# Projecting k in column quarters from raw ctx beside q, spreading it by on-chip transfers, rounding x later and issuing scores earlier

## The chip, the cores and the metric

The kernel runs on one core of one Trainium2 chip. The metric is device time in microseconds (us) of one execution; a number given as the time of a kernel is the median of its runs.

## The reference, cut to what matters

Two attention layers run one after the other on x and ctx, both 16 x 256 x 512 f32 (batch, channels, positions). Layer 0 has no softmax, so its product over positions can be taken in another order; layer 1 has one.

```python
# layer 0, x_2 = ctx
g_x = conv(g_w, g_b, x_2).T ; theta_x = conv(theta_w, theta_b, x).T ; phi_x = conv(phi_w, phi_b, x_2)
y = (theta_x @ phi_x / 512) @ g_x
x1 = batch_norm(conv(w_w, w_b, y)) + x
# layer 1, x2 = ctx, D = 32
q = einsum('bcn,dc->bnd', x1, Wq) + bq
k = einsum('bcn,dc->bdn', x2, Wk) + bk[:, None]
v = einsum('bcn,dc->bdn', x2, Wv) + bv[:, None]
attn = softmax(einsum('bnd,bdm->bnm', q, k), axis=2)
out = einsum('bcm,bnm->bcn', v, attn) + x1
```

## The kernel before, in words

Each batch is tiled as 2 channel tiles of 128 by 512 positions (`CK` = 2, `NT` = 4 position tiles of 128). Most large products are made with rounded operands (fp32r): each operand is a high part plus a low part, and three of the four cross products are summed (`split_product`). So every such operand costs a rounding (a copy or cast that writes the high part) and a subtraction (the low part). Small products (M, t1, the transposes, q) use plain f32.

The order of work is written out by hand for each engine. `run_slots` issues slot -1 (layer 0 of batch 0), slots 0 and 1, a loop of six trips with two slots each (2 to 13), slot 14, and slot 15 (layer 1 only). Slot b holds layer 1 of batch b and layer 0 of batch a = b + 1. In a looped slot TensorE's order was: scores of b; the products pgv0 and pgv1 of a (phi, g and v together, one position tile each); k of a; pgv2, pgv3; the 16 transposes of the probabilities of b; theta; M = g phi^T (`product_mt`); then, mixed with the attention steps of b (12 for channel half 0, 12 for half 1): t1, wy0, wy1 (from which DVE makes x1 of a), and q of a after the second step of half 1.

PSUM has eight banks: `s_ps` 0 to 3 (scores, then transposed probabilities; q in `s_ps[2]`), `pv_ps` 0 and 1 (attention output; k shares `pv_ps[0]`), and two ring banks used in turn by pgv0 to pgv3, theta, M, t1, wy0, wy1. `project_pgv` for tile j >= 2 waits until DVE has read tile j - 2 from the same ring bank (`pgv_saved`, line 475).

k before: Wk^T is repeated four times along the output columns, so that one product gives k on all four groups of 32 partitions (128 x 512), which the scores need because they run as four row groups of 32. It takes six matmuls of 512 columns (two channel tiles by three cross products). ScalarE writes `k_h` (line 284), DVE `k_l` (line 481).

q: eight f32 matmuls of 128 columns, four column groups of 32 by two channel tiles (line 719); a trace shows 16 PE entries for it. ScalarE writes `q_h` (line 323), DVE `q_l` (line 487); the scores (line 731) wait for `q_l`.

VectorE (DVE) at the end of a looped slot: theta_l, the ctx rounding of batch b + 2 (`split_high`, line 390), t1_l (line 494), the x rounding of batch b + 2 (`split_x_high`, line 396), x1 in two halves (`save_x1`, line 503), out half 0 (line 511), q_l, out half 1; then the four row maxima of the next slot's scores (line 459). GpSimd makes ctx_l (line 245) after the ctx rounding and x_l (line 251) after the x rounding. SyncE (SP) issues the loads of ctx and x for batch b + 2 and the two stores of a batch, each behind a wait, in one queue:

```python
sp.wait_ge(ctx_h_done, count(b, 1, 1))
sp.wait_ge(ctx_l_done, count(b, 1, 1))
sp.dma_start(ctx_sb[p][:], ctx_rows[n + 2])
sp.wait_ge(x1_saved, count(b, CK, CK))
sp.dma_start(x_sb[p][:], x_rows[n + 2])
```

## Time and profile before

| what | value |
|---|---|
| median of 3 runs | 353.46 us (353.31 to 353.72) |
| the profiled execution's own time | 353.79 us |
| its span, first to last instruction | 352.0 us |
| TensorE busy (matmul), share of the span | 336.2 us, 96% |
| VectorE busy | 261.6 us, 74% |
| ScalarE busy | 160.7 us, 46% |
| GpSimd busy | 75.6 us, 21% |
| granted TensorE clock | 1.000 |
| HBM traffic | 26.4 MB, mean 75 GB/s |

The span is what the profile sees; the execution's own time lies 1.79 us above it. "Busy" for TensorE includes time in which pipelined matmuls overlap, so the distance between the starts of two neighbouring matmuls is the cost of one, not its duration. A wait is given with the engine and line that ended it.

### The profile page before, as it was taken

To read this page: it belongs to the slowest core of one execution; us is meant where nothing else is said; L and a number is where in the kernel's file an instruction comes from. 1 tells how busy PE (TensorE), PEld (TensorE's weight loads), DVE (VectorE), ACT (ScalarE), POOL (GpSimd) and SP (SyncE) were. 2 spreads that over 40 slices of the span, in tenths; PEclk is the share of its full clock that TensorE was granted. 3 is DMA by queue.
4 is the path that set the end of the run, shared out by engine and by line. 5 is a ranking of instruction groups with operands and counts; after the bars stand their busy time and mean duration, and the time that the engine had idled before them with its cause. 6 is when DMAs were issued, how large, how long until landed. Compare 5 with 4: busy or idle time off the path is not lost.

```text
span 352.0 us, 5600 instructions
## 1 busy us (share of the span) xinstructions
PE 336.2 (96%) x1943; PEld 259.0 (74%) x1943; DVE 261.6 (74%) x501; ACT 160.7 (46%) x372; POOL 75.6 (21%) x36
## 2 busy tenths in 40 slices
PE   7998999999999999999999999999999999999996
PEld 2666778686877868687786877868687786867854
DVE  4867778686886878688677867868688687868673
ACT  4247264360825427073461816436082542806440
POOL 1250503205050220504013050320505022050000
PEclk9999999999999999999999999999999999999999
DMA  7410040310404022040401304031040502200012
GB/s 271 158 61 1 30 152 0 114 66 32 149 1 179 0 93 86 30 149 0 178 0 60 119 30 149 0 128 50 30 149 0 179 0 86 92 32 30 0 39 82
DMA packets 14025, 26.45 MB, mean 75 GB/s; under 512 B 1216, under 2 KB 1216, under 8 KB 14016
## 3 DMA queue, kind: packets, MB, share of 16 engines
q1 hardware_dynamic: 13872, 26.32, 20.7%
q8 instruction: 6, 0.10, 0.1%
q10 hardware_dynamic: 144, 0.01, 0.0%
q14 instruction: 3, 0.02, 0.0%
HBM read 17.93 MB, written 8.39 MB: 75 GB/s over the span
## 4 chain that ended last, share of the span: by engine, by line
PE 77%; DVE 12%; issue 5%; ACT 4%; DMA 1%; DVEq 0%
PE ring_ps L646 32%; PE pv_ps L772 18%; PE s_ps L739 7%; PE pv_ps L646 6%; DVE x L503 5%; PE s_ps L731 4%; DVE x_h L396 4%; PE ring_ps L691 4%; PE s_ps L719 3%; PE ring_ps L700 2%; ACT t_h L318 2%; ACT probs L294 1%; DMA ctx_sb<-ctx_dram 1%; DVE ctx_l L440 1%; ACT probs L299 0%
## 5 line engine op out<-in xcount | busy, mean ns | idle before, releaser
L245 POOL TENSOR_TENSOR ctx_l<-ctx_sb,ctx_h 128x1024 fp32r<-128x1024 f32 x15 | 36.0, 2398 | 219.6 <-DVE ctx_h L390 219.6
L294 ACT ACTIVATE probs<-s_ps,negmax 128x512 f32<-128x512 f32 x64 | 44.3, 697 | 57.6 <-DVE negmax L459 57.6
L772 PE MATMUL pv_ps<-pt_l,v_h 128*128 128x512 f32 x128 | 54.9, 429 | 0.1
L772 PE MATMUL pv_ps<-pt_h,v_h 128*128 128x512 f32 x128 | 52.1, 407 | 0.4 <-ACT pt_h L305 0.4
L772 PE MATMUL pv_ps<-pt_h,v_l 128*128 128x512 f32 x128 | 50.8, 397 | 0.0
L511 DVE SCALAR_TENSOR_TENSOR out_sb<-pv_ps,vec,x 128x512 f32<-128x512 f32 x32 | 23.8, 744 | 27.5 <-PE pv_ps L772 27.5
L646 PE MATMUL ring_ps<-pgv_wh,ctx_h 128*128 128x512 f32 x128 | 42.1, 410 | 1.7 <-ACT pgv_wh L279 1.0
L459 DVE TENSOR_REDUCE negmax<-s_ps 128x1 f32<-128x512 f32 x64 | 39.8, 683 | 3.9 <-PE s_ps L731 2.0
L474 DVE TENSOR_TENSOR phig<-ring_ps,pack_a 128x256 f32<-128x256 f32 x64 | 27.0, 422 | 20.3 <-ACT v_h L289 20.2
L251 POOL TENSOR_TENSOR x_l<-x_sb,x_h 128x1024 fp32r<-128x1024 f32 x16 | 38.1, 2383 | 13.3 <-DVE x_h L396 13.3
L646 PE MATMUL ring_ps<-pgv_wl,ctx_h 128*128 128x512 f32 x128 | 40.3, 396 | 0.3 <-DVE pgv_wl L443 0.3
L646 PE MATMUL ring_ps<-pgv_wh,ctx_l 128*128 128x512 f32 x128 | 40.3, 395 | 0.0
L517 DVE TENSOR_TENSOR pt_l<-s_ps,pt_h 128x512 fp32r<-128x512 f32 x62 | 38.4, 679 | 0.5 <-ACT pt_h L305 0.5
L323 ACT ACTIVATE q_h<-s_ps,vec 128x128 fp32r<-128x128 f32 x16 | 5.9, 368 | 65.5 <-PE s_ps L719 65.5
L305 ACT CAST pt_h<-s_ps 128x512 fp32r<-128x512 f32 x62 | 31.9, 602 | 1.1 <-PE s_ps L739 0.2
L646 PEld LDWEIGHTS ring_ps<-pgv_wh,ctx_h 128*128 128x128 f32 x128 | 22.6, 188 | 12.8 <-issue 5.7
L289 ACT CAST v_h<-ring_ps 128x256 fp32r<-128x256 f32 x64 | 24.0, 374 | 16.2 <-PE ring_ps L646 14.7
L739 PE MATMUL s_ps<-pack_a,probs 128*128 128x128 f32 x248 | 30.2, 273 | 1.0 <-ACT probs L299 1.0
L772 PEld LDWEIGHTS pv_ps<-pt_l,v_h 128*128 128x128 f32 x128 | 24.0, 188 | 8.8 <-issue 3.1
L739 PEld LDWEIGHTS s_ps<-pack_a,probs 128*128 128x128 f32 x248 | 28.1, 142 | 2.9 <-DVE probs L467 1.1
L646 PEld LDWEIGHTS ring_ps<-pgv_wl,ctx_h 128*128 128x128 f32 x128 | 24.0, 188 | 6.4 <-DVE pgv_wl L443 0.8
L646 PEld LDWEIGHTS ring_ps<-pgv_wh,ctx_l 128*128 128x128 f32 x128 | 24.0, 188 | 6.0 <-issue 0.3
(88 smaller groups left out, 533.2 us busy)
## 6 DMA issues: line engine op xcount, KB each, us to landing
ctx_sb<-ctx_dram SPq DMA_DIRECT2D x16, 512.0 KB, 3.5
x_sb<-x_dram SPq DMA_DIRECT2D x16, 512.0 KB, 4.3
out_dram<-out_sb SPq DMA_DIRECT2D x32, 256.0 KB, 2.0
pgv_raw<-w_pgv_dram SPq DMA_DIRECT2D x1, 512.0 KB, 5.0
pack_a<-w_pack_a_dram SPq DMA_DIRECT2D x1, 320.0 KB, 5.3
pack_b<-w_pack_b_dram SPq DMA_DIRECT2D x1, 288.0 KB, 6.4
vec<-vectors_dram ACTq DMA_DIRECT2D x1, 7.5 KB, 2.8
```

The costliest lines, as they stand in the source:

```text
L245: nc.gpsimd.tensor_tensor(ctx_l[b.parity][:], ctx_sb[b.parity][:], ctx_h[b.parity][:].bitcast(F32), ALU.subtract).then_inc(ctx_l_done, 1)
L251: nc.gpsimd.tensor_tensor(x_l[:], x_sb[a.parity][:], x_h[:].bitcast(F32), ALU.subtract).then_inc(x_l_done, 1)
L289: nc.scalar.copy(v_h[a.parity][:, j, :], bank(a, f"pgv{j}")[:, PG:]).then_inc(vh_saved, 1)
L294: nc.scalar.activation(probs[:, j, :], s_ps[j][:], ACT.Exp, bias=negmax[:, j:j + 1], accum_out=rowsum[:, j:j + 1]).then_inc(exp_done, 1)
L305: nc.scalar.copy(pt_h[:, i, :], pt_bank(i, last_batch)[:]).then_inc(pth_saved, 1)
L459: nc.vector.tensor_reduce(negmax[:, j:j + 1], s_ps[j][:], AX_X, ALU.max, negate=True).then_inc(negmax_done, 1)
L474: nc.vector.tensor_tensor(phig[:, j, :], src[:, 0:PG], bpg, ALU.add)
L511: nc.vector.scalar_tensor_tensor(out_sb[b.parity][:, c, :], pv_ps[c][:], vec[:, COL_BV + c:COL_BV + c + 1], x1[b.parity][:, c, :], ALU.add ...
L517: nc.vector.tensor_tensor(pt_l[:, i, :], pt_bank(i, last_batch)[:], pt_h[:, i, :].bitcast(F32), ALU.subtract).then_inc(ptl_saved, 1)
L646: last = nc.tensor.matmul(dst, stationary[i], moving[j], start=(n == 0 and m == 0), stop=(n == 2 and m == len(pairs) - 1))
L739: return nc.tensor.transpose(pt_bank(i, last_batch)[:, j * P:(j + 1) * P], probs[:, j, i * P:(i + 1) * P], ident)
L772: last = nc.tensor.matmul(pv_ps[c][:], v[p][:, i, c * P:(c + 1) * P], pt[:, i, :], start=(step == 0), stop=(step == 3 * NT - 1))
```

## The change

k of a batch is now made like q: eight plain f32 matmuls of 128 columns straight from the loaded ctx, column group g holding position quarter g of k. The result, 128 x 128, is rounded and split (`k_parts`) and then copied by 16 DMAs of 32 partitions each from `k_parts` to `k_all`, where each of the four groups of 32 partitions holds all of k (`spread_k`, issued by SP). k of batch b + 2 is made in slot b, right before q of b + 1, in the bank `s_ps[3]`. The x rounding goes behind x1, out half 0 and q_l. The scores of a are issued at the end of slot b, before the last four steps of attention half 1, which become the first work of slot b + 1. M is now made after the transposes. DVE rounds no Wk at the start.

```diff
-        k_ps = pv_ps[0]
-        q_ps = s_ps[2]
+        q_ps, k_ps = s_ps[2], s_ps[3]
...
+            def spread_k(a):
+
+                p = a.parity
+                sp.wait_ge(kl_saved, count(a, 1, 1))
+                for part in range(REP):
+                    for group in range(REP):
+                        sp.dma_start(k_all[p][group * D:(group + 1) * D, :, part * P:(part + 1) * P].bitcast(F32),
+                                     k_parts[p][part * D:(part + 1) * D].bitcast(F32)).then_inc(k_spread[p], 16)
...
             def slot(b, layer0, layer1):
...
                 if not layer1:
+                    spread_k(b.plus(1))
+                    spread_k(b.plus(2))
                     return
...
+                    sp.wait_ge(k_ready, count(b, 1, 1))
...
-                for c in range(CK):
-                    sp.wait_ge(out_saved, count(b, CK, c + 1))
-                    sp.dma_start(out_rows[n, c], out_sb[p][:, c, :]).then_inc(stored[p], 16)
+                store(b, 0)
+                if is_at_most(b, B - 3):
+                    spread_k(b.plus(2))
+                store(b, 1)
...
             def finish(a, b):
 
-                if is_at_most(b, B - 3):
-                    split_x_high(b.plus(2))
                 for c in range(CK):
                     save_x1(a, c)
...
                 else:
+                    save_k_low(a.plus(1))
                     save_out(b, 0)
                     save_q_low(a)
+                    split_x_high(b.plus(2))
...
+                first = 2 if is_second(a) else 0
+                for j in range(NT):
+                    row_max(b, j)
+                if is_at_least(b, 1):
+                    if first == 0 and layer0:
+                        save_pgv(a, 0)
+                    save_out(b.plus(-1), 1)
+                    if layer0:
+                        save_pgv(a, 1)
...
             def project_k(a):
-                p = a.parity
-                pe.wait_ge(ctx_l_done, count(a, 1, 1))
-                if is_at_least(a, 2):
-                    pe.wait_ge(out_saved, count(a.plus(-2), CK, 1))
-                elif is_at_least(a, 1):
+
+                pe.wait_ge(ctx_h_done, count(a, 1, 1))
+                if is_at_most(a, 0):
+                    pe.wait_ge(pack_a_loaded, 16)
+                elif is_at_least(a, 2):
+                    pe.wait_ge(ptl_saved, count(a.plus(-2), NT, NT))
+                else:
                     pe.wait_ge(kl_saved, count(a.plus(-1), 1, 1))
-                if is_at_most(a, 0):
-                    pe.wait_ge(weights_split, 5)
-                split_product(k_ps[:], [((wk_h[:, kk, :], wk_l[:, kk, :]), (ctx_h[p][:, kk, :], ctx_l[p][:, kk, :]))
-                                        for kk in range(CK)]).then_inc(k_ready, 1)
+                for kk in range(CK):
+                    for g in range(NT):
+                        last = nc.tensor.matmul(k_ps[g * D:(g + 1) * D, 0:P], wk[:, kk, :],
+                                                ctx_sb[a.parity][:, kk, g * P:(g + 1) * P],
+                                                start=(kk == 0), stop=(kk == CK - 1), tile_position=(0, g * D))
+                last.then_inc(k_ready, 1)
...
             def scores(b):
 
-                pe.wait_ge(kl_saved, count(b, 1, 1))
+                pe.wait_ge(k_spread[b.parity], (b.pair + 1) * SPREAD)
                 pe.wait_ge(ql_saved, count(b, 1, 1))
+                if is_at_most(b, B - 2):
+                    pe.wait_ge(kl_saved, count(b.plus(1), 1, 1))
```

How the order moves, on TensorE at the end of slot 0 (the looped slots are alike). Line 719 (710 in the changed kernel) is q, line 648 is k, line 772 (762) an attention step, line 731 (724) the scores, line 646 (633) pgv. Before:

```order
L719 MATMUL s_ps<-x_1,pack_b 32x128 [waits ptl_saved,x1_saved]
L719 MATMUL s_ps<-x_1,pack_b 32x128 x7
...
L731 MATMUL s_ps<-k_h,q_h 128x512 [waits ql_saved,kl_saved]
L731 MATMUL s_ps<-k_h,q_h 128x512 x3
L731 MATMUL s_ps<-k_l,q_h 128x512 x4
L731 MATMUL s_ps<-k_h,q_l 128x512 x4
L646 MATMUL ring_ps<-pgv_wh,ctx_h 128x512 [waits x1_saved,ctx_l_done]
```

Now:

```order
L648 MATMUL s_ps<-ctx_sb,pack_a 32x128 [waits ptl_saved,ctx_h_done]
L648 MATMUL s_ps<-ctx_sb,pack_a 32x128 x7
L710 MATMUL s_ps<-x_1,pack_b 32x128 [waits ptl_saved,x1_saved]
L710 MATMUL s_ps<-x_1,pack_b 32x128 x7
...
L724 MATMUL s_ps<-k_all,q_h 128x512 [waits kl_saved,ql_saved,k_spread1]
L724 MATMUL s_ps<-k_all,q_h 128x512 x7
L724 MATMUL s_ps<-k_all,q_l 128x512 x4
L762 MATMUL pv_ps<-pt_l,v_h 128x512 [waits ptl_saved]
...
L633 MATMUL ring_ps<-pgv_wh,ctx_h 128x512 [waits x1_saved,ctx_l_done]
```

Between q and the scores stood ten attention steps; now six stand there, and four follow the scores.

On SP's queue from slot 0 on. Lines 227 and 230 (242 and 245 in the changed kernel) are the loads of ctx and x, line 233 (227) a store, line 222 the transfers of k. Before:

```order
L227 DMA ctx_sb<-ctx_dram 128x2x512 [waits ctx_l_part_done,ctx_l_done,ctx_h_done]
L230 DMA x_sb<-x_dram 128x2x512 [waits x1_saved]
L233 DMA out_dram<-out_sb 128x512 [waits out_saved] x2
L227 DMA ctx_sb<-ctx_dram 128x2x512 [waits ctx_l_done,ctx_h_done]
```

Now, from slot -1 on:

```order
L222 DMA k_all<-k_parts 32x2x128 [waits kl_saved]
L222 DMA k_all<-k_parts 32x2x128 x15
L222 DMA k_all<-k_parts 32x2x128 [waits kl_saved]
L222 DMA k_all<-k_parts 32x2x128 x15
L242 DMA ctx_sb<-ctx_dram 128x2x512 [waits k_ready,ctx_l_part_done,ctx_l_done,ctx_h_done]
L245 DMA x_sb<-x_dram 128x2x512 [waits x1_saved]
L227 DMA out_dram<-out_sb 128x512 [waits out_saved]
L222 DMA k_all<-k_parts 32x2x128 [waits kl_saved]
L222 DMA k_all<-k_parts 32x2x128 x15
L227 DMA out_dram<-out_sb 128x512 [waits out_saved]
L242 DMA ctx_sb<-ctx_dram 128x2x512 [waits k_ready,ctx_l_done,ctx_h_done]
```

Sixteen transfers now stand between a batch's two stores, and thirty-two ahead of the first load of slot 0.

## Rows read from the trace of the kernel before

**Rows 1.** The page: busy us by engine (share of the span), and TensorE's granted clock

```profile
PE 336.2 (96%) x1943; PEld 259.0 (74%) x1943; DVE 261.6 (74%) x501; ACT 160.7 (46%) x372; POOL 75.6 (21%) x36
...
PEclk9999999999999999999999999999999999999999
```

**Rows 2.** Timeline of PE: start us, us, engine, line; around q in a looped slot

```profile
145.02 0.39 PE L772 MATMUL pv_ps<-pt_h,v_l 128*128 128x512 f32 x1
145.94 0.64 PE L719 MATMUL s_ps<-x,pack_b 128*32 128x128 f32 x16 [0.53 <-DVE x L503]
146.51 0.50 PE L772 MATMUL pv_ps<-pt_l,v_h 128*128 128x512 f32 x1
```

**Rows 3.** Timeline of PE: around q in the first two-layer slot

```profile
41.10 0.40 PE L772 MATMUL pv_ps<-pt_h,v_l 128*128 128x512 f32 x1
41.42 0.64 PE L719 MATMUL s_ps<-x,pack_b 128*32 128x128 f32 x16
```

**Rows 4.** Timeline of PE: first product, k, and what follows k, looped slot

```profile
149.94 0.73 PE L646 MATMUL ring_ps<-pgv_wh,ctx_h 128*128 128x512 f32 x2
...
152.84 0.63 PE L646 MATMUL pv_ps<-ctx_h,wk_h 128*128 128x512 f32 x2
...
154.24 0.63 PE L646 MATMUL ring_ps<-pgv_wh,ctx_h 128*128 128x512 f32 x2
```

**Rows 5.** Timeline of PE: transposes, then theta, looped slot

```profile
157.04 1.91 PE L739 MATMUL s_ps<-pack_a,probs 128*128 128x128 f32 x16
158.70 0.71 PE L646 MATMUL ring_ps<-x_h,wtheta_h 128*128 128x512 f32 x2
159.25 0.63 PE L646 MATMUL ring_ps<-x_h,wtheta_l 128*128 128x512 f32 x2
```

**Rows 6.** Timeline of DVE: end of a looped slot; last line from the first slot

```profile
142.71 1.85 DVE L396 CAST x_h<-x_sb 128x1024 fp32r<-128x1024 f32 x1
144.48 1.40 DVE L503 SCALAR_TENSOR_TENSOR x<-ring_ps,bn_shift,x_sb 128x512 f32<-128x512 f32 x2
145.80 0.73 DVE L511 SCALAR_TENSOR_TENSOR out_sb<-pv_ps,vec,x 128x512 f32<-128x512 f32 x1
147.05 0.35 DVE L487 SCALAR_TENSOR_TENSOR q_l<-s_ps,vec,q_h 128x128 fp32r<-128x128 f32 x1 [0.51 <-ACT q_h L323]
...
38.79 0.69 DVE L396 CAST x_h<-x_sb 128x1024 fp32r<-128x1024 f32 x1
```

**Rows 7.** Timeline of ACT: v of the first and of the second product, looped slot

```profile
151.64 0.37 ACT L289 CAST v_h<-ring_ps 128x256 fp32r<-128x256 f32 x1
...
153.25 0.38 ACT L289 CAST v_h<-ring_ps 128x256 fp32r<-128x256 f32 x1
```

**Rows 8.** Timeline of DVE: last read of the second product's bank, looped slot

```profile
154.00 0.41 DVE L475 TENSOR_TENSOR v_l<-ring_ps,v_h 128x256 fp32r<-128x256 f32 x1
```

**Rows 9.** Timeline of SP's queue: DMA issues at the start

```profile
2.26 0.43 SPq L212 DMA_DIRECT2D x_sb<-x_dram  x1
2.74 0.63 SPq L213 DMA_DIRECT2D pack_b<-w_pack_b_dram  x1
3.40 0.47 SPq L214 DMA_DIRECT2D ctx_sb<-ctx_dram  x1
```

**Rows 10.** DMA issues of the page: KB each, median us from issue to landing

```profile
ctx_sb<-ctx_dram SPq DMA_DIRECT2D x16, 512.0 KB, 3.5
...
out_dram<-out_sb SPq DMA_DIRECT2D x32, 256.0 KB, 2.0
```

**Rows 11.** Timeline of PE: first k, first scores, first attention step, last q

```profile
17.32 0.71 PE L646 MATMUL pv_ps<-ctx_h,wk_h 128*128 128x512 f32 x2
...
26.72 0.51 PE L731 MATMUL s_ps<-k_h,q_h 32*128 32x512 f32 x4
...
35.83 0.48 PE L772 MATMUL pv_ps<-pt_h,v_h 128*128 128x512 f32 x1
...
332.77 0.65 PE L719 MATMUL s_ps<-x,pack_b 128*32 128x128 f32 x16
```

More of the change, by code:

```diff
@@ L138, in xattn_kernel @@
         q_l = sb("q_l", [P, P], F32R)
-        k_h = [sb(f"k_h{p}", [P, N], F32R) for p in range(2)]
-        k_l = [sb(f"k_l{p}", [P, N], F32R) for p in range(2)]
+        k_parts = [sb(f"k_parts{p}", [P, 2, P], F32R) for p in range(2)]
+        k_all = [sb(f"k_all{p}", [P, 2, N], F32R) for p in range(2)]
         negmax = sb("negmax", [P, NT])
@@ L154, in xattn_kernel @@
         stored = [sem(f"stored{p}") for p in range(2)]
+        k_spread = [sem(f"k_spread{p}") for p in range(2)]
+        SPREAD = 16 * REP * REP
         bn_steps, std_ready = sem("bn_steps"), sem("std_ready")
@@ L283, in save_k_high @@
                 act.wait_ge(k_ready, count(a, 1, 1))
[L284 removed]
+                nc.scalar.activation(k_parts[a.parity][:, 0], k_ps[:, 0:P], ACT.Identity,
                                      bias=vec[:, COL_BK:COL_BK + 1]).then_inc(kh_saved, 1)
@@ L378, in slot @@
+                        save_k_high(a.plus(1))
+                        save_q_high(a)
                 else:
@@ L609, in slot @@
+                    return
+                first = 2 if is_second(a) else 0
+                for j in range(NT):
[4 more added lines that the diff above has]
+                    save_out(b.plus(-1), 1)
+                    if layer0:
+                        save_pgv(a, 1)
+                if not layer0:
                     row_inverse(b, 0)
@@ L614, in slot @@
                     normalise(b, 3)
-                    save_out(b.plus(-1), 1)
                     save_pt_low(b, True)
@@ L618, in slot @@
                     save_out(b, 1)
+                    return
+                row_inverse(b, 0)
+                row_inverse(b, 1)
+                save_pgv(a, 2)
+                normalise(b, 0)
+                normalise(b, 1)
+                save_pgv(a, 3)
+                save_theta_low(a)
+                if is_last_but_one(b):
+                    save_pt_low(b, False, range(3))
+                    save_t1_low(a)
+                    save_pt_low(b, False, range(3, NT))
+                else:
+                    save_pt_low(b, False)
+                    split_high(b.plus(2))
+                    save_t1_low(a)
+                finish(a, b)
             run_slots(dve, slot)
@@ L724, in scores @@
             def scores(b):
-                pe.wait_ge(kl_saved, count(b, 1, 1))
+                pe.wait_ge(k_spread[b.parity], (b.pair + 1) * SPREAD)
                 pe.wait_ge(ql_saved, count(b, 1, 1))
-                for n, (q, k) in enumerate(((q_h, k_h), (q_h, k_l), (q_l, k_h))):
+                if is_at_most(b, B - 2):
+                    pe.wait_ge(kl_saved, count(b.plus(1), 1, 1))
+                for n, (q, k) in enumerate(((q_h, 0), (q_h, 1), (q_l, 0))):
                     for g in range(NT):
                         rows = slice(g * D, (g + 1) * D)
-                        done = nc.tensor.matmul(s_ps[g][:], q[rows, :], k[b.parity][rows, :], start=(n == 0),
+                        done = nc.tensor.matmul(s_ps[g][:], q[rows, :], k_all[b.parity][rows, k, :], start=(n == 0),
                                                 stop=(n == 2), tile_position=(g * D, 0))
@@ L761, in attend @@
                     i, n = divmod(step, 3)
-                    if step == 0:
-                        if c == 0 and is_at_most(b, B - 2):
-                            pe.wait_ge(kl_saved, count(b.plus(1), 1, 1))
-                        if is_at_least(b, 1):
-                            pe.wait_ge(out_saved, count(b.plus(-1), CK, c + 1))
+                    if step == 0 and is_at_least(b, 1):
+                        pe.wait_ge(out_saved, count(b.plus(-1), CK, c + 1))
                     if c == 0 and n == 0:
@@ L845, in slot @@
                     attend(b, 1, range(3 * NT))
+                    return
+                for j in range(2 if is_second(a) else 0, NT):
+                    project_pgv(a, j)
+                project_theta(a)
+                if is_last_but_one(b):
+                    product_mt(a)
+                    transpose_probs(b, False)
+                    product_t1(a)
+                    attend(b, 0, range(0, 4))
+                    product_wy(a, 0)
+                    product_wy(a, 1)
+                    attend(b, 0, range(4, 10))
+                    project_q(a)
+                    attend(b, 0, range(10, 3 * NT))
+                    attend(b, 1, range(0, 4))
+                    scores(a)
+                    attend(b, 1, range(4, 8))
+                else:
+                    transpose_probs(b, False)
+                    product_mt(a)
+                    attend(b, 0, range(0, 5))
+                    product_t1(a)
+                    attend(b, 0, range(5, 9))
+                    product_wy(a, 0)
+                    product_wy(a, 1)
+                    attend(b, 0, range(9, 3 * NT))
+                    attend(b, 1, range(0, 2))
+                    project_k(a.plus(1))
+                    project_q(a)
+                    attend(b, 1, range(2, 8))
+                    scores(a)
             run_slots(pe, slot)
```

161 lines of the change are left out of this document (32 added, 129 removed).

## The prediction

> **What bounds the kernel now.** I read the page first: TensorE is busy for 336.2 of 352.0 us, and its granted clock stands at 9 in every slice [rows 1]. So a change counts by what it takes from TensorE's order, or by a wait it makes or removes there. Then the timeline of TensorE. A matmul costs the distance between starts. q of slot 0 starts at 41.42, q of the slot five later at 145.94 [rows 2, 3]: (145.94 - 41.42) / 5 = 20.90 us a slot. Only one wait is left in a looped slot: between the last attention step and q, 0.92 us from start to start, where slot 0, without the wait, has 0.32 [rows 2, 3]. DVE's x1 (line 503) ends it, and DVE's timeline says why x1 is late: the x rounding stands ahead of it and takes 1.85 us [rows 6]. Matmuls apart, nothing else holds TensorE in a slot.
>
> **The change, per looped slot.**
> - k leaves its old place: 154.24 - 152.84 = **-1.40** [rows 4].
> - k comes back in q's form. q costs 146.51 - 145.94 = 0.57 [rows 2]; the shape is the same and k borders on q: **+0.57**.
> - x1 no longer stands behind the x rounding. It starts at 144.48 because the rounding ends there, although wy0 is about 0.9 us older by the 0.40 us that a product takes; and k now fills 0.57 us before q. The wait goes: 0.92 - 0.32 = **-0.60**.
> - M follows the transposes, plain f32 behind plain f32. One return to rounded operands disappears; it costs 0.55 against 0.46 us [rows 5]: **-0.09**.
> - The scores and four attention steps change places. Columns and changes of form stay: 0.
> - New waits. Without k between pgv1 and pgv3, the ring banks come free late. From pgv0's start (149.94) v of tile 0 comes at 1.70, of tile 1 at 3.31, and DVE lets go of tile 1's bank at 154.41, 4.47 after [rows 4, 7, 8]. The first pair after scores was about 0.1 slower, so 4.37. TensorE wants pgv3 at 3 x 1.40 = 4.20. The wait is 0.17, plus some 0.1 for a restart: **+0.30** with rounding up for tile 0's bank, which comes free just at 2.80. Ends: 0 (ScalarE earlier, since the maxima start earlier), and 0.6 (both banks late, with a restart each).
>
> Sum: -1.22, so 19.68 us a slot. Thirteen slots lie from q of slot 0 to q of slot 13: **-15.9**.
>
> What covers the rest. The x rounding moves to where GpSimd is idle, so I take 0.69 us as in slot 0, not 1.85 [rows 6]; the next row maxima still start on time. q_l has to be ready for the earlier scores. From k's start: k ends at 0.57, q at 1.14, six steps and a change of form end at 2.64. q_l followed q's end by 0.54 and takes 0.35 [rows 2, 6]. With k_l on the same pattern it ends at 1.46, then out 0.73, then q_l 0.35: 2.54. Scores are free of a wait by 0.1 us only.
>
> **SP's queue.** Issues follow each other at 0.48 and 0.66 us, durations 0.43 to 0.63 [rows 9]; these are bounds for one small transfer too, and a smaller one could be cheaper, which I cannot see. I take d = 0.45, next to the shortest duration, as each moves 32 KB against 288 to 512 KB. Sixteen are 7.2 us. Then come store 1, the next ctx load (3.5 us to landing [rows 10]) and the ctx rounding, which stands on DVE ahead of t1_l and x1. Once that load is late the slot is the length of this circle. Its fixed part: 5.5 us from the ctx rounding to store 0 (t1_l, wy, five attention steps, k, k_l, out; my estimate from the starts above), 0.5 each for two stores, 3.5 landing: 10.0 us. 10.0 + 7.2 = 17.2 against 19.68: hidden, with 2.5 us to spare, up to d = 0.605.
>
> **The start.** k of batch 0 starts at 17.32 [rows 11]; k_h and k_l behind it end near 18.8. Sixteen issues end at 26.0, and the last lands 2.0 later, as a store does [rows 10]: 28.0. TensorE could reach the first scores at 25.7, so it waits; before they stood at 26.72 [rows 11]: +1.3. In slot 0 attention began 9.11 after the scores (35.83 - 26.72). Now theta waits for DVE's tile 2, which stands behind the reciprocal of the fourth exponential, and M comes behind the transposes: I get 10.1. With k's 0.57 less the saved 0.32 in front of q: +0.2. **q of slot 0 comes 2.5 us later.** The load of ctx 2 goes out behind 32 transfers near 33.5 and lands at 37, before its rounding near 40.
>
> **The end.** From q of slot 13 to q of slot 14: -1.40 for k, +0.30 ring, +0.20 for M waiting on tile 3: **-0.9**. After the last q (332.77 [rows 11]) the scores stand 0.9 us earlier, but an output of 0.73 us comes ahead of the normalising: **-0.25**.
>
> **Sum:** 2.5 - 15.9 - 0.9 - 0.25 = -14.5. Span 352.0 - 14.5 = 337.5; the execution's own time lies 1.79 above, 339.3. The median of the runs was 0.33 below the profiled execution: **339.0 us**.
>
> **A rule that speaks against the change.** In the trace issues go out 0.5 us apart although one load takes 3.5 us to land [rows 9, 10]; so SP doesn't wait for a landing, and I charge sixteen transfers sixteen issues and one landing, 9.2 us. The Trainium skill, page "DMA: Bandwidth & Descriptors", section "Rules for kernel authors", advises to coalesce small transfers, because under 64 KB one pays mostly overhead. The fixed cost that its section "Anatomy of one DMA" gives for GpSimd's path is about 2.0 us; paid one by one that would be an estimated 32 us for sixteen.
>
> **The rivals.**
> - *A, no ring wait.* ScalarE's exponentials start some 0.9 us earlier relative to pgv0. For: v of tile 1 was queued behind them [rows 7]. Against: v of tile 0 still comes at pgv0's own pace. 13 x 0.3 less: **335**.
> - *B, small waits at tight places*: q_l (0.1 us to spare), both ring banks, t1_l behind four low parts and the ctx rounding. Each late by 0.1 to 0.2 plus a restart of 0.1: 0.3 to 0.6 a slot, **343 to 347**.
> - *C, the queue just decides*: d between 0.605 and 0.66. Time = 339 + 16 x 0.155 + 224 x (d - 0.605): 13 x 16 issues in the looped circle and 16 at the start, these late from 0.45 on. That is 341.5 to **354**.
> - *D, slower than before: the queue decides outright.* Same place, d above 0.66. 0.66 is the longest distance seen [rows 9]; in a loop each issue also meets the sequencer's fetches. At 0.70 the time is **363**. For: one of two distances seen is that long. Against: the durations of the other issues are 0.43 to 0.47.
> - *E, transfers one after another.* At 2.0 us each, the landing time of a store [rows 10], the circle is 42 us: **654**. Against: the issues in rows 9, four times closer than that. The page's rule above would make this case.
> - *F, it doesn't do what it says*: the four column groups of k don't run side by side. Sixteen entries at the transposes' distance, (158.70 - 157.04) / 16 = 0.104 [rows 5], cost 1.66, not 0.57: 14 x 1.09 more, **354**. Against: q, of the same form, takes 0.57.
>
> **How the numbers follow.** The execution's time is split so: forecast 0.54 (337 to 342); A 0.13; B 0.18; C 0.08; D 0.04; E 0.01; F 0.02. The likeliest case gives 339.0. The range of 8 in 10 takes the forecast, A and most of B: 334 to 347. A measurement of this kernel can tell 0.2%, some 0.7 us, from no change. Slower are D, E, F and the top of C: 0.07; same 0.01; faster 0.92.
>
> **What would show it.** In the changed profile: k as 16 entries in about 0.57 us right before q, with no wait on x1; slots of 19.7 us between q's; the x rounding at 0.69 us; a wait of 0.2 us in front of pgv3 ended by DVE's v_l; first scores near 28, ended by a DMA; spread issues 0.45 us apart, ctx rounding not waiting for a DMA. The forecast is wrong if the ctx rounding waits for its load in looped slots, if scores wait for q_l or the transfers there, or if the slot stays above 20.2 us.

## The result, and the profile after

The changed kernel takes **360.33 us** (median of four, 359.57 to 361.37) against 353.40 of the kernel before (353.31 to 353.72): ratio 1.0195, 95% interval 1.0172 to 1.0218. It is slower, by some 2%, and 21 us above the forecast of 339.0. The execution that was profiled took 360.86 us, its span is 359.1.

The page of the changed kernel: busy us by engine, the granted clock, the chain that ended last by engine, and two rows of the DMA issues (KB each, us from issue to landing).

```profile
PE 329.7 (92%) x2102; PEld 245.8 (68%) x2103; DVE 240.6 (67%) x499; ACT 154.9 (43%) x372; POOL 75.8 (21%) x36
...
PEclk9996999999999999999999999999999999999999
...
SPq 42%; PE 26%; DMA 15%; issue 8%; DVE 7%; ACT 2%; DVEq 0%
...
ctx_sb<-ctx_dram SPq DMA_DIRECT2D x16, 512.0 KB, 3.5
...
k_all<-k_parts SPq DMA_DIRECT2D x256, 32.0 KB, 1.9
```

TensorE is busy 6.5 us less than before, as it should be without the old k, yet its share falls from 96% to 92% [rows 1]: work went and waits came. The chain says where: 42% of it is SP's queue and 15% a DMA. Landing took what the prediction took, 3.5 us for ctx [rows 10], and 1.9 for a transfer of k.

**How the circle closes.** SP's queue in a looped slot (start us, us, engine, line; x16 is sixteen issues in one row):

```profile
155.17 0.37 SPq L227 DMA_DIRECT2D out_dram<-out_sb  x1
155.65 10.21 SPq L222 DMA_DIRECT2D k_all<-k_parts  x16
166.05 0.43 SPq L227 DMA_DIRECT2D out_dram<-out_sb  x1
167.10 0.41 SPq L242 DMA_DIRECT2D ctx_sb<-ctx_dram  x1
```

DVE beside it, from the slot's rounded low parts on. In brackets stands how long the engine was idle before, and what ended that:

```profile
144.84 2.47 DVE L524 TENSOR_TENSOR pt_l<-s_ps,pt_h 128x512 fp32r<-128x512 f32 x4
149.51 0.69 DVE L396 CAST ctx_h<-ctx_sb 128x1024 fp32r<-128x1024 f32 x1 [2.19 <-DMA ctx_sb<-ctx_dram]
150.12 0.42 DVE L501 TENSOR_TENSOR t_l<-ring_ps,t_h 128x256 fp32r<-128x256 f32 x1
...
154.26 0.74 DVE L518 SCALAR_TENSOR_TENSOR out_sb<-pv_ps,vec,x 128x512 f32<-128x512 f32 x1
```

And TensorE:

```profile
148.67 0.40 PE L633 MATMUL ring_ps<-theta_l,t_h 128*128 128x512 f32 x1
150.59 0.50 PE L633 MATMUL ring_ps<-theta_h,t_l 128*128 128x512 f32 x1 [1.53 <-DVE t_l L501]
...
152.88 0.64 PE L648 MATMUL s_ps<-ctx_sb,pack_a 128*32 128x128 f32 x16
153.34 0.62 PE L710 MATMUL s_ps<-x,pack_b 128*32 128x128 f32 x16
```

Read the three together. Output half 0 is saved at 154.26 + 0.74 = 155.00, its store goes out at 155.17, and the sixteen transfers of k hold the queue from 155.65 to 166.05: 10.40 us, **0.65 each**. Then store 1, then the load of ctx at 167.10. The load before that one, issued one slot earlier (145.28), is what the ctx rounding at 149.51 waited for: DVE had been idle for 2.19 us. DVE takes its work in order, so t_l stands behind that rounding at 150.12, and TensorE's product of theta_h and t_l waits 1.53 us for it. The circle's parts, from one ctx rounding to the next, in this slot and in the mean of the thirteen circles from slot 0 on:

| part | this slot | mean of 13 | forecast |
|---|---|---|---|
| ctx rounding (149.51) to store 0 (155.17) | 5.66 | 5.63 | 5.5 |
| store 0 to the first transfer | 0.48 | 0.49 | 0.5 |
| sixteen transfers | 10.40 | 10.46 | 7.2 |
| store 1 (166.05) to the load (167.10) | 1.05 | 0.86 | 0.5 |
| load to the next ctx rounding (170.49) | 3.39 | 3.68 | 3.5 |
| sum | 20.98 | **21.12** | 17.2 |

The stretch from store 1 to the load is 1.05 and 0.69 us by turns, and the load takes 3.24 to 4.23 us to the rounding. The slot read at q agrees. The last of the looped q's (that of slot 0 stands in the timeline of the start below):

```profile
321.81 0.62 PE L710 MATMUL s_ps<-x,pack_b 128*32 128x128 f32 x16
```

(321.81 - 47.22) / 13 = 21.12 us a slot, where the kernel before has 20.90 and the forecast 19.68. All issues of k over the whole run (min/median/max ns, then the first and last start):

```profile
L222 SPq DMA_DIRECT2D k_all<-k_parts x256: 585/597/1256, 18.3 to 333.7; - x128
```

The shortest of 256 is 585 ns, the median 597. The loads of ctx in the same queue have a median of 413 ns and the stores 372.

**The start.** TensorE from the first scores to q of slot 0:

```profile
30.74 1.23 PE L724 MATMUL s_ps<-k_all,q_h 32*128 32x512 f32 x8 [5.63 <-DMA k_all<-k_parts]
31.76 0.64 PE L724 MATMUL s_ps<-k_all,q_l 32*128 32x512 f32 x4
32.33 1.22 PE L633 MATMUL ring_ps<-pgv_wh,ctx_h 128*128 128x512 f32 x2
...
35.06 0.81 PE L633 MATMUL ring_ps<-pgv_wh,ctx_h 128*128 128x512 f32 x2
...
47.22 0.62 PE L710 MATMUL s_ps<-x,pack_b 128*32 128x128 f32 x16
```

The first scores wait 5.63 us for the last transfer of k of batch 0, and stand at 30.74, not at 28.0 (26.72 before [rows 11]). Behind the wait the clock is lower. The windows view (start:end, us, busy time of PE, PEld, DVE, ACT, POOL, then the granted clock, DMA share and GB/s):

```profile
18.00:30.70 12.70, 6.38 (x52) 3.98 (x51) 4.88 (x11) 3.34 (x7) 3.91 (x2) 0.92 0.17 43
30.70:35.00 4.30, 4.26 (x18) 3.00 (x19) 2.56 (x5) 1.85 (x5) 0.00 (x0) 0.50 0.21 53
```

From 30.70 to 35.00 the granted clock is 0.50, the lower of TensorE's two levels (1.2 of 2.4 GHz): the scores take 1.02 us to their next group instead of the 0.57 that the looped slots have, the first pgv product 2.73 instead of 1.40. Behind slot 0's scores the load of ctx for batch 2 goes out at 39.85, after 32 transfers, where 33.5 was forecast; the rounding that needs it waits 0.51 us for it, and TensorE doesn't wait for that.

The whole difference in span, 7.1 us, splits at the q's: slot 0's comes 5.8 later (47.22 against 41.42 [rows 3]), thirteen slots are 0.22 longer (+2.8), from q of slot 13 to the last q it is 1.1 shorter (18.47 against 19.58), and the end 0.4 shorter (18.82 against 19.23).

### The profile page after: what moved, and what is told of

It reads as the page before. It is cut to its first block, busy times and chain, and to the rows that moved or that the text cites. A ratio compares the mean times of both kernels' runs of the same rounds, so it can differ in the third digit from the quotient of the medians.

```text
span 359.1 us, 6221 instructions
## 1 busy us (share of the span) xinstructions
PE 329.7 (92%) x2102; PEld 245.8 (68%) x2103; DVE 240.6 (67%) x499; ACT 154.9 (43%) x372; POOL 75.8 (21%) x36
## 4 chain that ended last, share of the span: by engine, by line
SPq 42%; PE 26%; DMA 15%; issue 8%; DVE 7%; ACT 2%; DVEq 0%
SPq L222 38%; DMA ctx_sb<-ctx_dram 14%; PE ring_ps L633 9%; PE pv_ps L762 9%; SPq L227 3%; DVE out_sb L518 3%; PE s_ps L648 3%; DVE t_l L501 2%; ACT k_parts L300 1%; PE s_ps L732 1%; PE s_ps L724 1%; PE ring_ps L682 1%; DMA k_all<-k_parts 1%; DVE ctx_l L446 0%; PE ring_ps L789 0%
## 5 line engine op out<-in xcount | busy, mean ns | idle before, releaser
L762 PE MATMUL pv_ps<-pt_l,v_h 128*128 128x512 f32 x128 | 56.2, 439 | 0.0
L633 PE MATMUL ring_ps<-pgv_wh,ctx_h 128*128 128x512 f32 x128 | 44.3, 427 | 2.0 <-ACT pgv_wh L295 1.1
L300 ACT ACTIVATE k_parts<-s_ps,vec 128x128 fp32r<-128x128 f32 x16 | 5.9, 368 | 71.6 <-PE s_ps L648 71.6
L510 DVE SCALAR_TENSOR_TENSOR x<-ring_ps,bn_shift,x_sb 128x512 f32<-128x512 f32 x32 | 22.9, 748 | 8.9 <-PE ring_ps L633 8.9
```

What stands on the lines that cost most here:

```text
L633: last = nc.tensor.matmul(dst, stationary[i], moving[j], start=(n == 0 and m == 0), stop=(n == 2 and m == len(pairs) - 1))
L762: last = nc.tensor.matmul(pv_ps[c][:], v[p][:, i, c * P:(c + 1) * P], pt[:, i, :], start=(step == 0), stop=(step == 3 * NT - 1))
```

## The experiments

Eleven kernels, each compared with the kernel before on the same chip, whose median there was 353.81 to 353.84. "q of slot 0" and "slot" are read from starts of q, as above.

**1. The loads first.** The same instructions and the same sixteen transfers a slot, in another order on SP: ctx and x are loaded before the transfers of k, and the second store of a batch goes behind the next slot's transfers. It takes the load out of the circle and leaves the other engines' code as it is.

```diff
                 if not layer1:
                     spread_k(b.plus(1))
-                    spread_k(b.plus(2))
                     return
...
                     sp.dma_start(x_sb[p][:], x_rows[n + 2]).then_inc(x_loaded[p], 16)
+                if is_at_most(b, B - 2):
+                    spread_k(b.plus(1))
+                if is_at_least(b, 1):
+                    store(b.plus(-1), 1)
                 store(b, 0)
-                if is_at_most(b, B - 3):
-                    spread_k(b.plus(2))
-                store(b, 1)
+                if not layer0:
+                    store(b, 1)
```

> The same transfers, 16 for each batch, but the loads of ctx and x for batch b + 2 are issued ahead of the transfers of k that stood before them on SP's queue. Theory 1 (the queue is a circle: ctx rounding, k, 16 issues of 0.65 us, ctx load, ctx rounding): no ctx rounding waits for a DMA in the loop, slots from q to q fall from 21.12 to 19.5 to 19.8 us, the wait of 5.6 us before the first scores stays, so 13 x 1.4 = 18 us less than the changed kernel: 340 to 344 us. Rival (the transfers, or the new order on DVE and ScalarE, slow the slot by themselves, wherever the loads stand): slots stay at 20.9 us or above, 357 us or more.

Measured **342.38 us** (342.24 to 342.58), ratio 0.968 (0.9664 to 0.9696). SP's queue and DVE in a looped slot:

```profile
128.62 0.41 SPq L241 DMA_DIRECT2D ctx_sb<-ctx_dram  x1
129.22 0.40 SPq L244 DMA_DIRECT2D x_sb<-x_dram  x1
129.77 10.21 SPq L222 DMA_DIRECT2D k_all<-k_parts  x16
140.16 0.44 SPq L227 DMA_DIRECT2D out_dram<-out_sb  x1
```

```profile
139.14 2.47 DVE L526 TENSOR_TENSOR pt_l<-s_ps,pt_h 128x512 fp32r<-128x512 f32 x4
141.53 0.68 DVE L398 CAST ctx_h<-ctx_sb 128x1024 fp32r<-128x1024 f32 x1
```

The sixteen issues last 10.4 us as before, but the load stands ahead of them, and the ctx rounding follows the low parts without a wait. First scores and q of slot 0, then q of slot 13 (two pieces of TensorE's timeline):

```profile
31.14 1.23 PE L726 MATMUL s_ps<-k_all,q_h 32*128 32x512 f32 x8 [5.60 <-DMA k_all<-k_parts]
...
47.49 0.62 PE L712 MATMUL s_ps<-x,pack_b 128*32 128x128 f32 x16
```

```profile
303.16 0.62 PE L712 MATMUL s_ps<-x,pack_b 128*32 128x128 f32 x16
```

(303.16 - 47.49) / 13 = **19.67** us a slot; the forecast for a slot was 19.68. So the place of the load in the queue accounts for 13 x 1.45 = 18.9 us, all that the looped slots lost. The start is still late (5.60 us of wait, scores at 31.14): the transfers of batch 0 take as long as before.

**2. Four transfers instead of sixteen**, in the order of the changed kernel: each copies all 128 partitions of `k_parts` into one quarter of `k_all`'s columns. It leaves out the spreading over the groups, so its scores are made from the wrong columns; only its time is read.

```diff
                 for part in range(REP):
-                    for group in range(REP):
-                        sp.dma_start(k_all[p][group * D:(group + 1) * D, :, part * P:(part + 1) * P].bitcast(F32),
-                                     k_parts[p][part * D:(part + 1) * D].bitcast(F32)).then_inc(k_spread[p], 16)
+                    sp.dma_start(k_all[p][:, :, part * P:(part + 1) * P].bitcast(F32),
+                                 k_parts[p][:].bitcast(F32)).then_inc(k_spread[p], 16)
```

> The changed kernel with 4 transfers of all 128 partitions instead of 16 of 32 partitions for each batch, the same 512 KB in all, in the same place of the queue; k is then not spread over the groups, so the scores are computed from the wrong columns. Theory 1 (the number of issues counts, not the bytes): SP needs 4 x 0.45 to 0.65 = 1.8 to 2.6 us for a batch, the circle is 13 us, nothing waits for a load, slots of 19.5 to 19.8 us and no wait before the first scores (transfers end near 23): 332 to 337 us. Rival (the bytes moved inside SBUF, or their landing, hold the loads up): the ctx rounding still waits, 350 us or more. Also read: the duration of one issue. If it is 0.60 as for 32 partitions, a copy inside SBUF is dear to issue; if it is 0.43, the narrow shape was dear.

Measured **336.94 us** (335.98 to 337.8), ratio 0.9531 (0.9504 to 0.9557). q of slot 0 stands at 41.40, 0.02 us off the kernel before, the slot is 19.67. With the changed kernel's order and a quarter of the issues both losses are gone; the circle would be 10.7 + 2.6 = 13.3 us, well hidden. The first scores stand at 25.68, without a wait. The issues:

```profile
L221 SPq DMA_DIRECT2D k_all<-k_parts x64: 594/621/916, 19.0 to 301.4; - x64
```

One of these moves four times as much over four times as many partitions and costs 621 ns, not 597.

**3. The x rounding alone.** In the kernel before, the x rounding goes behind q_l; k stays where it was.

```diff
             def finish(a, b):
-                if is_at_most(b, B - 3):
-                    split_x_high(b.plus(2))
                 for c in range(CK):
                     save_x1(a, c)
...
                     save_out(b, 0)
                     save_q_low(a)
+                    split_x_high(b.plus(2))
```

> The kernel before with one part of the change alone: the x rounding of batch b + 2 stands behind x1, out half 0 and q_l on DVE. Theory: the wait before q goes (0.92 to 0.32 us from start to start in 13 looped slots) and the rounding takes 0.69 instead of 1.85 us because GpSimd is idle there: 13 x 0.60 = 7.8 us less, 345 to 346 us. Rival: the row maxima of the next slot, behind the rounding now, start later and the softmax chain gives the gain back: 352 to 354 us.

Measured **345.91 us** (345.64 to 346.08), ratio 0.9777 (0.976 to 0.9793). The slot is (305.30 - 41.49) / 13 = 20.29 us, 0.61 less than before; the forecast was 0.60. All sixteen x roundings take 0.68 us. This small part of the change brings 7.9 us by itself.

**4. The x rounding back ahead of x1**, in the kernel of experiment 1.

```diff
             def finish(a, b):
+                if is_at_most(b, B - 3):
+                    split_x_high(b.plus(2))
                 for c in range(CK):
                     save_x1(a, c)
...
                     save_q_low(a)
-                    split_x_high(b.plus(2))
```

> e1_loads_first with the x rounding back ahead of x1 on DVE, as in the kernel before. Theory (k now stands in the place of the wait for x1): x1 is late by 1.85 us of rounding again, but k's 0.46 us cover most of the wait before q, so a slot grows by 0.1 to 0.3 us: 1 to 4 us more than e1_loads_first's 342.4, 343.5 to 346.5 us. Rival (the rounding's new place carries the full 0.60 us a slot that it is worth alone, e3): 7.8 us more, 350 us.

Measured **353.69 us** (353.35 to 354.08, ten runs), ratio 0.9997 (0.9987 to 1.0006): 11.3 us above experiment 1, more than either theory gave. DVE, and GpSimd beside it:

```profile
143.30 2.47 DVE L526 TENSOR_TENSOR pt_l<-s_ps,pt_h 128x512 fp32r<-128x512 f32 x4
145.69 0.68 DVE L398 CAST ctx_h<-ctx_sb 128x1024 fp32r<-128x1024 f32 x1
146.56 0.42 DVE L503 TENSOR_TENSOR t_l<-ring_ps,t_h 128x256 fp32r<-128x256 f32 x1 [0.18 <-ACT t_h L336]
146.90 2.50 DVE L404 CAST x_h<-x_sb 128x1024 fp32r<-128x1024 f32 x1
149.32 1.40 DVE L512 SCALAR_TENSOR_TENSOR x<-ring_ps,bn_shift,x_sb 128x512 f32<-128x512 f32 x2
```

```profile
146.46 2.40 POOL L263 TENSOR_TENSOR ctx_l<-ctx_sb,ctx_h 128x1024 fp32r<-128x1024 f32 x1 [15.06 <-DVE ctx_h L398]
```

The same row in the kernel before:

```profile
141.62 2.40 POOL L245 TENSOR_TENSOR ctx_l<-ctx_sb,ctx_h 128x1024 fp32r<-128x1024 f32 x1 [15.51 <-DVE ctx_h L390]
```

The x rounding takes 2.50 us here, longer than the 1.85 of the kernel before [rows 6]. The four pt_l now stand between theta_l and the ctx rounding, which so comes closer to t_l; GpSimd's ctx_l, released by it, starts only 0.44 us ahead of the x rounding and lasts until 148.86. The rounding ends 0.54 us after that (149.40), as if it had done its work only then; alone it takes 0.68. In the kernel before it was the same: ctx_l lasts until 144.02, and the rounding [rows 6] ends at 144.56, again 0.54 us later. q waits 0.60 us on x1 in 14 slots, 8.4 us in all; from k's start to q's it is 1.25 us instead of 0.46, and the slot is 20.48, 0.81 longer. Neither theory had asked where GpSimd's work falls in the new order. The Trainium skill, page "SBUF — State Buffer", section "Terms", says that VectorE and GpSimd hold a shared port pair for whole instructions and the loser blocks. The x rounding agrees. Not every VectorE instruction is held, though: t_l, which reads PSUM for one of its two inputs, runs beside the same ctx_l in its usual 0.42 us.

**5. The scores behind all attention steps**, in the kernel of experiment 1: the last four steps go back ahead of the scores.

```diff
-                    attend(b, 1, range(0, 4))
-                    scores(a)
-                    attend(b, 1, range(4, 8))
+                    attend(b, 1, range(0, 8))
...
+                scores(b)
```

> e1_loads_first with the scores behind all twelve steps of attention half 1, as in the kernel before. Theory (the early scores buy something only through the ring banks: DVE's row maxima end later and hold pgv0's bank): pgv2 waits 0.3 to 0.4 us more a slot, 4 to 5 us in all, 346 to 348 us. Rival A (nothing waits on the scores, the softmax chain is covered): no change, 342 to 343 us. Rival B (the transposes wait for the probabilities): 0.9 us a slot, 354 us.

Measured **349.04 us** (348.27 to 349.42), ratio 0.9863 (0.9846 to 0.988): 6.7 us above experiment 1. TensorE at the third pgv product:

```profile
154.22 0.63 PE L635 MATMUL ring_ps<-pgv_wl,ctx_h 128*128 128x512 f32 x2
155.09 0.73 PE L635 MATMUL ring_ps<-pgv_wh,ctx_h 128*128 128x512 f32 x2 [0.24 <-DVE v_l L483]
```

It starts 0.87 us after the row ahead of it, where such rows follow at 0.47. The slot is 19.97, +0.30, which makes 3.9 us of thirteen, as expected; a wait of 2.0 us for probs in the last slot, which was not foreseen, is most of the rest, and takes the time 1 us above the range expected. So moving the scores up earns its place: four attention steps at 0.233 us give the row maxima, and all that DVE and ScalarE do behind them, 0.9 us of lead.

**6. Through HBM.** Experiment 1 with one store of `k_parts` to a scratch tensor and four loads of 128 KB that gather all of k, one for each group of 32 partitions, in place of the sixteen.

```diff
+                sp.dma_start(k_dram[p], k_parts[p][:].bitcast(F32)).then_inc(k_bounced[p], 16)
+                sp.wait_ge(k_bounced[p], (a.pair + 1) * 16)
+                for group in range(REP):
+                    sp.dma_start(k_all[p][group * D:(group + 1) * D].bitcast(F32).rearrange("d h (g n) -> d h g n", g=REP),
+                                 k_dram[p].rearrange("(g d) h n -> d h g n", d=D)).then_inc(k_spread[p], 16)
```

> As e1_loads_first, but k goes to a scratch buffer in HBM in one transfer of 128 partitions and comes back in four, one for each group of 32 partitions: 5 issues and two landings for a batch instead of 16 issues and one. Theory 1: slots as in e1_loads_first (19.5 to 19.8 us), since SP has time in both; the start is shorter, as the first k is there after 0.45 + 2.0 + 4 x 0.6 + 2.0 = 6.9 us instead of 12.3: about 5 us less than e1_loads_first, 335 to 339 us. Rival (landing through HBM is slow or holds up the loads behind SP's wait): no better than e1_loads_first. Also read: the duration of an issue for SBUF to HBM with 128 partitions and HBM to SBUF with 32.

Measured **338.58 us** (337.75 to 339.23), ratio 0.9577 (0.9559 to 0.9594), slot 19.67, q of slot 0 at 43.01. The same k in `k_all` by five issues instead of sixteen. They cost:

```profile
L222 SPq DMA_DIRECT2D k_scratch<-k_parts x16: 331/411/468, 19.3 to 301.1; - x16
```

```profile
L225 SPq DMA_DIRECT2D k_all<-k_scratch x64: 568/612/688, 21.1 to 304.9; - x64
```

**7. Thirty-two transfers of 16 KB**, experiment 1 with each transfer cut in two (high and low part apart), which also makes each a plain two-dimensional copy.

```diff
-                        sp.dma_start(k_all[p][group * D:(group + 1) * D, :, part * P:(part + 1) * P].bitcast(F32),
-                                     k_parts[p][part * D:(part + 1) * D].bitcast(F32)).then_inc(k_spread[p], 16)
+                        for half in range(2):
+                            sp.dma_start(k_all[p][group * D:(group + 1) * D, half, part * P:(part + 1) * P].bitcast(F32),
+                                         k_parts[p][part * D:(part + 1) * D, half].bitcast(F32)).then_inc(k_spread[p], 16)
```

> e1_loads_first with each transfer cut in two, high and low part apart, so that both sides are plain two-dimensional tiles of 32 rows x 128: 32 issues of 16 KB for a batch. Theory A (an issue is dear because its pattern has a middle dimension on both sides): an issue takes 0.35 to 0.45 us like a store's, 32 take 11 to 14 us, SP keeps up, slots stay at 19.7 us, 342 to 344 us. Theory B (a copy into SBUF in short rows is dear to issue whatever its form): 0.60 us and 0.64 from start to start, 20.5 us and four other issues for a batch, SP itself is the bound at 22.5 to 23 us a slot, and the start waits 10 us more: 385 to 395 us.

Measured **405.97 us** (405.09 to 407.09), ratio 1.1483 (1.1464 to 1.1503). SP's queue:

```profile
119.70 12.81 SPq L223 DMA_DIRECT2D k_all<-k_parts  x19
132.73 1.03 SPq L228 DMA_DIRECT2D out_dram<-out_sb  x2
134.54 0.41 SPq L242 DMA_DIRECT2D ctx_sb<-ctx_dram  x1
135.13 0.40 SPq L245 DMA_DIRECT2D x_sb<-x_dram  x1
135.59 14.47 SPq L223 DMA_DIRECT2D k_all<-k_parts  x23
```

The view runs from 120 to 150 us and cuts the first and the last row; each of the two groups has 32 issues, which take 0.66 and 0.64 us each. The queue never rests. Now 32 x 0.65 plus four other issues, some 22.8 us, is the slot (23.30 in the mean of thirteen), though the ctx load stands first. Half the bytes and one dimension less leave the issue at a median of 591 ns. Scores wait for `k_all` in fifteen slots, 50.2 us together, and the mean granted clock falls to 0.928. The sign was foreseen, the size missed by 11 us. Half of that lies where the sum counted nothing: from q of slot 13 to q of slot 14 (21.76 us, 18.49 in experiment 1) and behind the last q (21.1 against 18.9). The rest is in the slots; how much of it is the clock these runs don't separate.

**8. k of batch 0 first.** Experiment 1 with k of batch 0 made at the very start, ahead of its pgv products, since it needs only raw ctx and the weights. ScalarE's and DVE's steps on it move to the front with it; the diff shows TensorE's part.

```diff
                 if not layer1:
+                    project_k(a)
                     for j in range(NT):
                         project_pgv(a, j)
...
                     product_mt(a)
-                    project_k(a)
                     product_t1(a)
```

> e1_loads_first with k of batch 0 made as the first product of the kernel, from the raw ctx, before pgv0, so that its 16 transfers are issued from about 10 us on instead of 19. Theory (the start costs 5.6 us of wait and some 2.3 us of a lowered clock after it): the first scores stand at 25 to 26 us instead of 31.1, the clock stays at its full level, slots stay at 19.7 us: 7 to 8 us less than e1_loads_first, 334 to 336 us. Rival (ScalarE and DVE steps put in front of v of batch 0 delay the start, or the clock falls for another reason): 338 us or more.

Measured **337.08 us** (336.11 to 337.79), ratio 0.9517 (0.9494 to 0.954), a little above what was expected. TensorE at the start:

```profile
25.66 0.74 PE L726 MATMUL s_ps<-k_all,q_h 32*128 32x512 f32 x8
...
31.61 0.70 PE L635 MATMUL ring_ps<-x_h,wtheta_h 128*128 128x512 f32 x2 [1.98 <-DVE v_l L483]
```

```profile
31.60:35.00 3.40, 3.39 (x12) 2.81 (x13) 1.69 (x5) 1.68 (x4) 0.00 (x0) 0.60 0.22 56
```

k stands at 6.94 and its transfers run from 9.84 to 20.17, under other work; the first scores start at 25.66 without a wait, 5.5 us earlier. But a wait of 1.98 us comes before theta. In this execution the granted clock is 0.60 from 31.60 to 35.00, so that q of slot 0 gains only 4.5 (42.98). That is not so in each: of the four executions two took 337.8 us at a mean clock of 0.995, and two 336.1 and 336.4 at 1.000. The next experiment has one of the second kind.

**9. Whole rows.** Experiment 8 with `k_all` laid out so that a transfer writes 1 KB in a row on each partition, not two times 512 B. The scores read it with a stride.

```diff
-        k_all = [sb(f"k_all{p}", [P, 2, N], F32R) for p in range(2)]
+        k_all = [sb(f"k_all{p}", [P, REP, 2, P], F32R) for p in range(2)]
...
-                        sp.dma_start(k_all[p][group * D:(group + 1) * D, :, part * P:(part + 1) * P].bitcast(F32),
+                        sp.dma_start(k_all[p][group * D:(group + 1) * D, part].bitcast(F32),
```

> e9_k0_early with k_all laid out so that each transfer of k writes one contiguous row of 1 KB for each of its 32 partitions (high and low part side by side) instead of two of 512 B; the scores read it with a stride. Theory A (short or broken rows make an issue dear): an issue falls from 0.60 to about 0.4 us; the time stays at 337 us, since SP has time to spare there. Theory B (a copy from SBUF to SBUF is dear to issue): 0.6 us as before. Rival: the strided scores cost TensorE more, over 338 us.

Measured **336.89 us** (335.84 to 337.86), ratio 0.953 (0.9502 to 0.9558); issues:

```profile
L222 SPq DMA_DIRECT2D k_all<-k_parts x256: 512/591/1270, 9.9 to 308.9; - x128
```

The row's length is not what makes an issue long. TensorE at the wait before theta, and the windows view of the same stretch as in experiment 8:

```profile
31.63 0.70 PE L635 MATMUL ring_ps<-x_h,wtheta_h 128*128 128x512 f32 x2 [1.99 <-DVE v_l L483]
```

```profile
31.60:35.00 3.40, 3.37 (x24) 3.08 (x25) 2.41 (x6) 2.56 (x6) 0.00 (x0) 1.00 0.19 50
```

Up to here TensorE's rows lie within 0.05 us of experiment 8's, and the wait is the same, but the clock stays at 1.00 and q of slot 0 stands at 41.38. Experiment 2 has this wait too (2.02 us), a clock of 1.00 behind it, and q at 41.40. So behind a wait of 2 us the clock falls in some executions and not in others, and it costs 1.6 us where it does.

**10. Sixteen loads from HBM.** Experiment 1 with `k_parts` stored to a scratch tensor and the sixteen transfers reading from that.

```diff
+                sp.dma_start(k_dram[p], k_parts[p][:].bitcast(F32)).then_inc(k_bounced[p], 16)
+                sp.wait_ge(k_bounced[p], (a.pair + 1) * 16)
...
-                                     k_parts[p][part * D:(part + 1) * D].bitcast(F32)).then_inc(k_spread[p], 16)
+                                     k_dram[p][part * D:(part + 1) * D]).then_inc(k_spread[p], 16)
```

> e1_loads_first with k written to a scratch buffer in HBM in one transfer and brought back in the same 16 pieces of 32 partitions x 2 x 128. Theory B (source and destination both in SBUF make an issue dear): an issue takes 0.40 to 0.45 us like the loads of ctx. Theory A or C (the piece itself, its short rows or its 32 partitions, is dear): 0.60 us. The time: slots stay at 19.7 us if SP keeps up; the start is 4 us later than e1 by the second landing and the clock, 342 to 348 us.

Measured **344.28 us** (344.11 to 344.66), ratio 0.9733 (0.9717 to 0.975); scores wait 7.52 us at the start, the slot is 19.67. Issues:

```profile
L226 SPq DMA_DIRECT2D k_all<-k_scratch x256: 544/594/1764, 20.7 to 319.2; - x128
```

594 ns again, so it isn't the reason either that both ends lie in SBUF.

**11. Slot 0 in another order.** Experiment 8 with the first slot's v roundings on ScalarE between its exponentials, and DVE's parts of them between the row maxima, so that theta doesn't wait (the diff shows a part).

```diff
+                if first == 2:
+                    exponential(b, 0)
+                    save_v_high(a, 2)
+                    exponential(b, 1)
+                    save_v_high(a, 3)
+                    exponential(b, 2)
+                    exponential(b, 3)
...
                 for j in range(NT):
+                    if first == 2 and j == 3:
+                        save_pgv(a, 2)
                     row_max(b, j)
```

> e9_k0_early with the order of the kernel before on ScalarE and DVE in slot 0 alone: v and phi, g of tiles 2 and 3 are read between the exponentials and the maxima, so that theta need not wait for the fourth exponential. Theory (the 1.98 us of wait before theta in slot 0, and the lowered clock behind it, come from that order): q of slot 0 comes at 40.3 to 41 us instead of 42.98, 334 to 335.5 us. Rival (the softmax chain of slot 0 is longer then and takes it back): 336.5 to 337.5 us.

Measured **336.36 us** (336.14 to 337.93), ratio 0.952 (0.9494 to 0.9546). TensorE:

```profile
33.40 1.94 PE L755 MATMUL s_ps<-pack_a,probs 128*128 128x128 f32 x16 [1.91 <-ACT probs L317]
```

The wait before theta is gone and 1.91 us of wait for ScalarE's exponential stand before the transposes in its place. q of slot 0 is at 41.70. That is below the 42.98 of experiment 8, but only because the clock fell there; against the 41.38 of experiment 9, where it did not, the new order gains nothing. The ranges of experiments 8, 9 and 11 overlap; all three are 4.7 to 4.8% below the kernel before, and between them these runs don't decide.

## Why the prediction was wrong

**The step that failed is the sum of SP's circle.** The prediction named the circle and its threshold, and put it below the slot. Two terms were off, both to be seen in the table:

- *d, the price of a transfer.* "I take d = 0.45, next to the shortest duration, as each moves 32 KB". Measured 0.65 from start to start, 3.2 us more a slot for sixteen. Two slips: a duration was taken where the queue pays distances (0.48 where the duration is 0.43, [rows 9]), and that a smaller transfer is cheaper to issue had no row behind it. The bound from above, 0.66, stood in the same rows and was right. Experiments 2 and 7 show that the bytes hardly matter: 16, 32 and 128 KB cost 591, 597 and 621 ns.
- *The fixed part*: 10.7 in the mean, not 10.0. Half of the 0.7 is the stretch from store 1 to the load, 0.86 us where 0.5 was taken.

Rival C was the true mechanism with this fixed part too small: its formula at d = 0.65 gives 339 + 2.5 + 10.1 = 351.6, and thirteen times 0.66 more make 360.2, against 360.3. Rival D named the sign, at a d that wasn't needed. Against case B's 0.18, C and D together had 0.12; with 0.66 in the rows, the circle should have been worked out at both ends of d, and at 0.66 it stood at 20.6, above the slot of 19.68, even with the fixed part as forecast. (A slip without weight: F at 354 is within the 0.7 us that can't be told from the kernel before, so it belongs to "same", not to "slower".)

**The landing** was right: sixteen transfers cost one landing. The Trainium skill's rule to coalesce (page "DMA: Bandwidth & Descriptors", section "Rules for kernel authors") pointed the right way. The estimate by that page's fixed cost, which it gives for GpSimd's path, 32 us for sixteen, is not what happens on SP's queue: the rows show 10.4 us, and it is issue time on the queue. Experiment 6 coalesced, and gained 3.8 us over experiment 1.

**The start** cost 5.8, not 2.5. The transfers of batch 0 take 10.7 us, so the scores stand at 30.74, not 28.0, which is 2.7 of the 3.3 us missed. The rest is behind the wait: the lower clock, which the prediction did not price. Experiment 2, with neither the wait nor the lower clock, gives its size: from first scores to q of slot 0 it takes 15.72 us, the changed kernel 16.48. The prediction's own parts hold there: scores at 25.68 (forecast for TensorE 25.7), attention 9.99 us behind them (forecast 10.1). Experiment 8 shows that the late start need not be: k first, and the wait for the transfers is gone.

**What held**, most of it shown by experiment 1, where the circle is opened:

- the slot: 19.67 against 19.68. k costs 0.46 (145.37 to 145.83), forecast 0.57; the four pgv products take 5.91 us (130.26 to theta at 136.17) where four times 1.40 are 5.60: +0.31, forecast +0.30;
- the wait on x1: 0.61 in experiment 3, forecast 0.60, and it came from the x rounding beside GpSimd, as experiment 4 shows;
- scores free of a wait for q_l: it ends at 147.41 + 0.34 = 147.75, scores start at 147.97. The margin was put at 0.1;
- the end: -1.5 in all in the changed kernel, forecast -1.15. So rivals A, B, E and F fall.

**What stays open** is why an issue of k takes 0.60 us where a load of ctx takes 0.41. Not the row's length (experiment 9), not bytes, partitions or the middle dimension (2, 7), not the source memory (10). In the queue's own terms the gap is smaller: the load of x follows that of ctx at 0.60 us in experiment 1 (128.62, 129.22), with a wait that has long been met between them, beside 0.65 for the transfers. In experiment 6 a store of 128 KB out of `k_parts` takes 411 ns and loads of 128 KB into `k_all` 612; [rows 9] have 0.63 for pack_b among 0.43 to 0.47. The writes into `k_all` are all slow, but no run gave them another destination.

## What to carry to other kernels

In these runs a small on-chip copy costs its queue 0.65 us from issue to issue, whether it moves 16 or 128 KB; sixteen of them are a 10 us obstacle to whatever is queued behind, so count issues, and put the loads that close a circle ahead of them. When a quantity has a threshold, work the sum out at both ends of its measured bounds before choosing between them. And an instruction that is slow because another engine is busy (the x rounding) can be had back by moving it, but its price moves with the other engine's work (0.68, 1.85 or 2.50 us here). Last, two executions of one kernel can differ by 1.6 us through the clock at one place; look at the clock of each before reading a difference of that size.

## What was not expected of the hardware

- SP's queue: medians of 591 to 621 ns an issue for small transfers into `k_all`, 0.65 from start to start, for 16 to 128 KB, 32 or 128 partitions, SBUF or HBM as source, beside 413 for a load of 512 KB.
- TensorE's granted clock: 0.50 from 30.70 to 35.00 after an idle 5.63 us. The wait put the scores 5.06 us later than in experiment 2, and q 5.82: one wait at the start can cost more than its length. Behind an idle 2 us at one and the same place it was 0.60 from 31.60 to 35.00 in one profile (experiment 8) and 1.00 in two others (experiments 2 and 9).
- Four column groups of plain f32 matmuls bordering on q of the same form cost 0.46 us, less than q's own 0.57, which includes the change of form.
